# A decoder layer on eight cores: second norm interleaved, query bias by TensorE, halved Silu, loads in 2048-byte pieces

**Profiler page.** The page is one execution under the profiler, slowest core; times in us unless marked ns, Lnnn a source line. Parts: engine busy times, 40 slices in busy tenths (PEclk is TensorE's granted clock), DMA queues, the critical chain, the costliest instruction groups (busy, mean ns, idle before and its releaser), DMA issues.

```text
span 84.6 us, 3032 instructions; the slowest of 8 cores (83.4 to 84.7 us)
## 1 busy us (share of the span) xinstructions
PE 73.0 (86%) x1199; PEld 58.2 (69%) x1200; DVE 61.3 (72%) x266; ACT 53.7 (63%) x133; POOL 16.2 (19%) x54
## 2 busy tenths in 40 slices
PE   5999789998958899999769977999999979698850
PEld 5987457775936687768656957878888867496620
DVE  0620455877799999999977957699799467497950
ACT  2324798886796769999952335599888708606310
POOL 3370300810006000022004620000000006347200
PEclk9999999999999999999999999999999999999999
DMA  1799689998700002122200000000000000000001
GB/s 33 176 152 164 180 211 340 249 264 298 267 20 8 4 8 62 15 45 77 95 23 8 0 0 0 4 0 8 0 8 0 0 0 8 0 0 4 0 16 47
DMA packets 3931, 5.91 MB, mean 70 GB/s; under 512 B 1211, under 2 KB 2766, under 8 KB 3790
## 3 DMA queue, kind: packets, MB, share of 16 engines
q1 hardware_dynamic: 3550, 5.56, 25.0%
q10 hardware_dynamic: 368, 0.16, 0.8%
HBM read 5.45 MB, written 0.28 MB: 68 GB/s over the span
## 4 chain that ended last, share of the span: by engine, by line
DVE 33%; PE 32%; DMA 14%; SPq 10%; issue 4%; ACT 3%; DVEq 0%
DMA beta<-beta_scratch 8%; PE ps L387 7%; DMA beta_scratch<-bsig 6%; PE ps L569 5%; DVE yt L1080 5%; DVE pr_s L1071 5%; PE ps L557 5%; PE ps L546 4%; PE ps L582 3%; SPq L329 3%; DVE wt L1090 2%; PE ps L528 2%; DVE small L1038 2%; DVE wf L1088 2%; ACT pb L790 2%
## 5 line engine op out<-in xcount | busy, mean ns | idle before, releaser
L387 PE MATMUL ps<-ones 128*128 128x128 f32 x116 | 18.9, 308 | 1.0 <-DVE ones L969 1.0
L387 PEld LDWEIGHTS ps<-ones 128*128 128x128 f32 x116 | 16.6, 216 | 2.0 <-DVE ones L969 1.0
L790 ACT ACTIVATE pb<-sc,mx 128x128 f32<-128x128 f32 x32 | 10.1, 390 | 1.9 <-DVE mx L1188 1.8
L981 DVE SCALAR_TENSOR_TENSOR KQ<-feat 128x512 f32<-128x512 f32 x8 | 5.5, 692 | 7.5 <-ACT feat L690 7.5
L690 ACT ACTIVATE feat<-ps 128x512 f32<-128x512 f32 x16 | 8.4, 593 | 2.8 <-PE ps L380 2.8
L1188 DVE CUSTOM_DVE_ANT_0 sc<-ps,side_r,mq 128x128 f32<-128x128 f32 x32 | 9.0, 347 | 0.8 <-PE ps L546 0.8
L380 PE MATMUL ps<-xT,wqk_s 128*128 128x256 f32 x32 | 8.5, 404 | 1.0 <-DMA wqk_s<-in_wqk 0.6
L380 PEld LDWEIGHTS ps<-xT,wqk_s 128*128 128x128 f32 x32 | 5.8, 200 | 2.9 <-DMA wqk_s<-in_wqk 1.1
L800 ACT ACTIVATE pt<-ps 128x512 f32<-128x512 f32 x6 | 3.5, 591 | 3.9 <-PE ps L557 3.9
L460 PEld LDWEIGHTS ps<-xw_s,ctx_s 128*128 128x128 f32 x32 | 4.3, 191 | 2.0 <-issue 1.7
L1080 DVE TENSOR_TENSOR yt<-yt,pr_s 128x15 f32<-128x15 f32 (+11 forms) x33 | 5.3, 199 | 0.0
(11 more groups left out here) (167 smaller groups left out, 147.1 us busy)
## 6 DMA issues: line engine op xcount, KB each, us to landing
ctx_s<-in_ctxT SPq DMA_DIRECT2D x1, 1024.0 KB, 8.9
fw_f<-in_fw SPq DMA_DIRECT2D x1, 768.0 KB, 8.7
wqk_s<-in_wqk SPq DMA_DIRECT2D x2, 256.0 KB, 5.2
wqk_s<-in_wqk SPq DMA_DIRECT2D x1, 512.0 KB, 7.7
wv_s<-in_wv SPq DMA_DIRECT2D x1, 512.0 KB, 10.1
wo_s<-in_wo SPq DMA_DIRECT2D x1, 512.0 KB, 6.8
side_r<-side_scratch SPq DMA_DIRECT2D x2, 256.0 KB
tri_s<-in_tri SPq DMA_DIRECT2D x2, 128.0 KB, 8.5
```

Source lines behind the costliest of these rows:

```text
L387: nc.tensor.matmul(ps[:, k, 0:P], ones[:, :], ones[:, :], start=True, stop=True)
L790: last = nc.scalar.activation(pb[:, u % 2, i, :], sc[:, u % 2, i, :], ACT.Exp, bias=mx[:, u % 2, i:i + 1], scale=-1.0)
L981: nc.vector.scalar_tensor_tensor(out=KQ[:, u // PC, :, SLOTS[u % PC]].rearrange("p b a t -> p b (a t)"), in0=ex[:, u % 2, :].rearrange("p ...
```

**Timings so far.**

| | before |
|---|---|
| device time, median of 3 (lowest to highest) | 86.77 us (86.67 to 87.29) |
| profiled execution: its own time / span of its slowest core | 86.81 us / 84.7 us |
| granted TensorE clock, all cores | 0.994 to 1.000 |
| busy share: PE, DVE, ACT, POOL | 86%, 72%, 63%, 19% |
| DMA | 3931 packets, 5.91 MB |
| chain that ended last, share by engine | DVE 33%, PE 32%, DMA 14%, SyncE's queue 10%, issue 4%, ACT 3% |

**Computes.**

```python
x = x + fast_weight_attention(layernorm(x))          # 16 heads, key/query features, sigmoid(beta), own layer norm
x = x + cross_attention(layernorm(x), ctx, mask, bias)
    # Q = x @ WQ.T + WQ_b; K, V from ctx; T = Q K / sqrt(8) + bias, masked; softmax(T) V; @ WO.T + WO_b
x = x + ffn(layernorm(x))
    # gate = silu(bitlinear(x, w_gate)); up = bitlinear(x, w_up); bitlinear(gate * up, w_down)
```

**Patch.** Six edits. The steps of the two tiles' second norm are interleaved, and VectorE adds epsilon for both tiles. The query bias is a matmul of a diagonal matrix `qd` with ones, accumulated ahead of the projection, so that the copies only mask: VectorE does it in one product for each tile (all 4 heads of tile 0, 3 of tile 1) and ScalarE takes one head of tile 1. The second tile's transposition is issued ahead of the query matmuls of that tile and after only one of the first. `keep_warm` there falls from 8 and 1 + 1 to 4. Silu and its product are cut in halves of 256 columns. `wv`, `wo`, `fw` and `ctx` are loaded by 2, 2, 3 and 4 instructions of 2048 bytes per partition in place of one each.

```diff
-Q_ACT = (1, 2)
-EPS_DVE = ((0, 0), (0, 1), (2, 1))
+Q_ACT = (0, 1)
+EPS_DVE = ((0, 0), (0, 1), (2, 0), (2, 1))
...
-            sp.dma_start(wv_s[:, :], wv).then_inc(wv_in, 16)
+            for n in range(2):
+                sp.dma_start(wv_s[:, 512 * n:512 * n + 512], wv[:, 512 * n:512 * n + 512]).then_inc(wv_in, 16)
...
-            sp.dma_start(wo_s[:, :, :], wo).then_inc(wo_in, 16)
-            sp.dma_start(fw_f[:, :, :], fw).then_inc(fw_in, 16)
+            for n in range(2):
+                sp.dma_start(wo_s[:, 4 * n:4 * n + 4, :], wo[:, 4 * n:4 * n + 4, :]).then_inc(wo_in, 16)
+            for k in range(3):
+                sp.dma_start(fw_f[:, k, :], fw[:, k, :]).then_inc(fw_in, 16)
             sp.wait_ge(beta_sent, 16)
             sp.dma_start(beta[:, :, :], bass.AP(tensor=beta_dram.tensor, offset=0,
                                                 ap=[[T, P], [P * T, NC], [1, T]])).then_inc(beta_in, 16)
-            sp.dma_start(ctx_s[:, :], ctxT).then_inc(ctx_in, 16)
+            for n in CONTEXT:
+                sp.dma_start(ctx_s[:, 512 * n:512 * n + 512], ctxT[:, 512 * n:512 * n + 512]).then_inc(ctx_in, 16)
...
-            keep_warm(8, 1)
+            keep_warm(4, 1)
...
-            for j in range(TILES):
+            pe.wait_ge(qb_ready, 1)
+
+            def bias(j):
+
+                for n in range(1 - j, 2):
+                    nc.tensor.matmul(p_q[j][n], qd[:, :], ones[:, :], start=True, stop=False)
+
+            def turn_x1(j):
+
                 pe.wait_ge(x1n_ready, j + 1)
                 nc.tensor.transpose(p_x1T[j], x1n[:, j, :], id_s[:, :]).then_inc(x1T_full, 1)
-                keep_warm(1, 1)
+
+            def query(j, n):
+
                 pe.wait_ge(x1T_ready, j + 1)
-                for n in ((1, 0), (0, 1))[j]:
-                    nc.tensor.matmul(p_q[j][n], xw_s[:, 0, :], x1T[:, P * j:P * j + P], start=True, stop=True).then_inc(xq_full, 1)
+                nc.tensor.matmul(p_q[j][n], xw_s[:, 0, :], x1T[:, P * j:P * j + P], start=False, stop=True).then_inc(xq_full, 1)
+
+            bias(0)
+            turn_x1(0)
+            bias(1)
+            query(0, 1)
+            turn_x1(1)
+            query(1, 1)
+            query(1, 0)
             keep_warm(WARM, 1)
...
-            for j in range(TILES):
-                act.wait_ge(xq_full, (2, 3)[j])
-                for h in range(Q_ACT[j]):
-                    last = nc.scalar.activation(Qx[:, :, h, G8 * j:G8 * j + G8], p_q[j][0].rearrange("p (b t) -> p t b", t=T),
-                                                ACT.Identity, scale=qm[:, h:h + 1], bias=qb[:, h:h + 1])
-                last.then_inc(qx_act, 1)
+            act.wait_ge(xq_full, TILES + 1)
+            for h in range(Q_ACT[1]):
+                last = nc.scalar.activation(Qx[:, :, h, G8:2 * G8], p_q[1][0].rearrange("p (b t) -> p t b", t=T),
+                                            ACT.Copy, scale=qm[:, h:h + 1])
+            last.then_inc(qx_act, 1)
...
-                nc.scalar.activation(th[:, j, :], p_gate[j], ACT.Silu, scale=fq[:, j, 3:4]).then_inc(silu_done, 1)
+                for n in range(2):
+                    m = slice(2 * P * n, 2 * P * n + 2 * P)
+                    nc.scalar.activation(th[:, j, m], p_gate[j][:, m], ACT.Silu, scale=fq[:, j, 3:4]).then_inc(silu_done, 1)
...
-            nc.gpsimd.tensor_tensor(qb[:, :], qm[:, :], xc_s[:, 0:1].broadcast_to([P, HG]), ALU.mult).then_inc(qb_ready, 1)
+            nc.gpsimd.tensor_tensor(qd[:, :], id_s[:, :], xc_s[:, 0:1].broadcast_to([P, P]), ALU.mult).then_inc(qb_ready, 1)
...
+            def add_residual(j):          # the sum into xs, as before, without waiting for it
+            def second_stats(j, ready):   # bn_stats
+            def second_mean(j, ready):    # bn_aggr
+            def second_variance(j, ready):  # + epsilon, on VectorE
...
             for j in range(TILES):
                 dve.wait_ge(att_full, j + 1)
                 norm.append(row_stats(1, p_att[j], j))
-                if j == 0:
-
-                    dve.wait_ge(var_ready, norm[j])
-                    scale_rows(j)
+                dve.wait_ge(var_ready, norm[j])
+                scale_rows(j)
             dve.wait_ge(xs_biased, TILES)
-            norm1 = []
-            for j in range(TILES):
-                if j >= 1:
-                    dve.wait_ge(var_ready, norm[j])
-                    scale_rows(j)
-                dve.wait_ge(rstd_ready, norm[j])
-                link(nc.vector.scalar_tensor_tensor(out=xs[:, j, :], in0=xa[:, j, :], scalar=rstd[:, 1, j:j + 1],
-                                                    in1=xs[:, j, :], op0=ALU.mult, op1=ALU.add))
-                norm1.append(row_stats(2, xs[:, j, :], j))
+            sum0 = add_residual(0)
+            stats0 = second_stats(0, sum0)
+            sum1 = add_residual(1)
+            mean0 = second_mean(0, stats0)
+            stats1 = second_stats(1, sum1)
+            norm1 = [second_variance(0, mean0)]
+            mean1 = second_mean(1, stats1)
+            norm1.append(second_variance(1, mean1))
             for j in range(TILES):
                 normalise(2, x1n, xs, j, norm1[j]).then_inc(x1n_ready, 1)
             def take_queries(j):
-                dve.wait_ge(xq_full, (1, 4)[j])
+                dve.wait_ge(xq_full, j + 1)
                 dve.wait_ge(qb_ready, 1)
-                for h in range(Q_ACT[j], HG):
-                    last = nc.vector.tensor_scalar(Qx[:, :, h, G8 * j:G8 * j + G8], p_q[j][1].rearrange("p (b t) -> p t b", t=T),
-                                                   qm[:, h:h + 1], qb[:, h:h + 1], ALU.mult, ALU.add)
-                last.then_inc(qx_dve, 1)
+                lo = Q_ACT[j]
+                full = [P, T, HG - lo, G8]
+                nc.vector.tensor_tensor(Qx[:, :, lo:, G8 * j:G8 * j + G8],
+                                        p_q[j][1].rearrange("p (b t) -> p t b", t=T).unsqueeze(2).broadcast_to(full),
+                                        qm[:, lo:].unsqueeze(1).unsqueeze(3).broadcast_to(full), ALU.mult).then_inc(qx_dve, 1)
...
-                dve.wait_ge(silu_done, j + 1)
-                joined[j] = mark(nc.vector.tensor_tensor(hh[:, j, :], p_up[j], th[:, j, :], ALU.mult))
+                for n in range(2):
+                    m = slice(2 * P * n, 2 * P * n + 2 * P)
+                    dve.wait_ge(silu_done, 2 * j + n + 1)
+                    joined[j] = mark(nc.vector.tensor_tensor(hh[:, j, m], p_up[j][:, m], th[:, j, m], ALU.mult))
```

More of the change, by code:

```diff
@@ L132, in decoder_layer @@
         qm = sb("qm", [P, HG])
-        qb = sb("qb", [P, HG])
+        qd = sb("qd", [P, P])
         ones = sb("ones", [P, P])
@@ L462, in context_values @@
                 produced(mm, ("xv", n))
-            pe.wait_ge(wv_in, 16)
+            pe.wait_ge(wv_in, 32)
             values(0)
@@ L474, in _ @@
             values(3)
-            pe.wait_ge(wo_in, 16)
+            pe.wait_ge(wo_in, 32)
             pe.wait_ge(relu_done, PAIRS)
@@ L482, in _ @@
             pe.wait_ge(gram_dve, NQ + 1)
-            pe.wait_ge(ctx_in, 16)
+            pe.wait_ge(ctx_in, 64)
             pe.wait_ge(xw_in, 16)
@@ L534, in scores @@
                 if p == 0:
-                    pe.wait_ge(qx_act, TILES)
+                    pe.wait_ge(qx_act, 1)
                     pe.wait_ge(qx_dve, TILES)
@@ L738, in _ @@
                                                ACT.Copy), ("vo", k, e))
-            act.wait_ge(fw_in, 16)
+            act.wait_ge(fw_in, 48)
             for k in range(3):
@@ L1141, in scale_rows @@
                                                     in1=rows[:, 0, :], op0=ALU.subtract, op1=ALU.mult))
+            def add_residual(j):
+                dve.wait_ge(rstd_ready, norm[j])
+                return mark(nc.vector.scalar_tensor_tensor(out=xs[:, j, :], in0=xa[:, j, :], scalar=rstd[:, 1, j:j + 1],
+                                                           in1=xs[:, j, :], op0=ALU.mult, op1=ALU.add))
+            def second_stats(j, ready):
+                after(ready)
+                return mark(nc.vector.bn_stats(stats[:, 2, j, :], xs[:, j, :]))
+            def second_mean(j, ready):
+                after(ready)
+                return mark(nc.vector.bn_aggr(mv[:, 2, j, :], stats[:, 2, j, :]))
+            def second_variance(j, ready):
+                after(ready)
+                nc.vector.tensor_scalar(rstd[:, 2, j:j + 1], mv[:, 2, j, 1:2], LN_EPS, 1.0, ALU.add, ALU.mult).then_inc(var_ready, 1)
+                norms[0] += 1
+                return norms[0]
             drained(dve, ("rows",))
```

**Estimate beforehand.** The prediction took the path between the two attention stages, where nothing overlaps, and the loads and last part as where the change acts. Sum: 86.77 - 0.5 (queries) - 0.1 (halves) - 0.15 (loads) = 86.0 us, range 85.2 to 87.1.

**After the run.** Change in run time: -0.66%.

| | before | after |
|---|---|---|
| device time, median of 21 runs each, in turn on one chip | 87.18 us | 86.73 us |
| lowest of them | 86.28 us | 85.91 us |
| ratio after / before | | 0.9934, 95% interval 0.9906 to 0.9962 |
| solve's last transposition to VectorE's last instruction | 38.28 us | 37.66 us |

The kernel became 0.66% faster, 0.57 us at 86.77 us.

What follows compares the result with a forecast made beforehand.

Steps and rivals of the forecast that it cites:

- The query stage: Query matmuls and masked copies between the attention stages: one matmul ahead of tile 1, single products; 0.5 us off the path.
- The interleaved norm: Second norm before the query matmuls: gives nothing; tile 0's rows some 0.2 us later, tile 1's as before.
- Silu and product in halves: Last part: tile 1's product ends 0.3 us sooner, but idle matmuls fill TensorE's queue; 0.1 us gained.
- The loads: Beta's return behind wo and fw: up to 0.9 us sooner or about 0.5 us later; 0.15 us gain counted.
- The level: Starting time of the whole kernel from which the forecast gains were subtracted: 86.77 us.
- The strongest way to the other side: Beta delayed 0.5 us or more, tile 0's later rows costing 0.2 us, slower single products: 87.4 us; no separate chance.

**Why the prediction was right about the place and wrong about one term.**

The kernel gained 0.57 us (ratio 0.9934, interval 0.9906 to 0.9962). The main cause is the query stage: with that part alone, norm, Silu and loads as before, the scores started 0.68 us sooner behind the solve, and the kernel took 0.9896 of the time before (0.9849 to 0.9943). I had forecast 0.77 us. What failed is the term for the loads.

- **The query stage, forecast 0.5 us: right.** The single matmul ahead of tile 1's turn, VectorE starting after the first of tile 1's matmuls, and one product for three heads were to bring the scores forward by 0.5 us, the later tile 0 included. In the traces they start 7.97 us behind the solve's last transposition in place of 8.51, 0.54 us sooner. By the rows the parts are 0.14 us (the turn, less the later tile 0), 0.24 us (the wait for one matmul, not two) and 0.17 us (0.56 us of product in place of 0.73 us of two copies). ScalarE's one head ends last, 0.1 us behind the product, as forecast. Two small errors cancel: the turn gave 0.27 us, not 0.33, and tile 0 came 0.13 us later, not 0.2.
- **The interleaved norm, forecast to gain nothing and to bring tile 0 0.2 us later: right in what it costs, not in tile 1.** Tile 0's rows came 0.13 us later, tile 1's 0.14 us sooner, where I had said no sooner. With the steps put back in turn and all else as changed the scores started 7.83 us behind the solve, 0.14 us sooner than with the interleaving. TensorE must turn and project tile 0 before it turns tile 1, so tile 1's rows lie ready and their gain is worth nothing. Of the 0.68 us the query part can give, the interleaving takes 0.14 back.
- **Silu and product in halves, forecast 0.1 us: the size right, the way to it not.** With both whole again the stretch from the scores' start to VectorE's last instruction took 29.77 us, not 29.69. The product was to end 0.3 us sooner and ended 0.13 sooner: its wait for ScalarE fell only from 0.49 to 0.28 us, and two halves take 0.76 us, not 0.69. The 12 idle matmuls that I had named stand in TensorE's queue ahead of the transposition of tile 0's hidden rows; four others stand ahead of that of tile 1's and hold its start where it was, and the 0.08 us come from its running through in 0.60 us in place of 0.69.
- **The loads, counted as a gain of 0.15 us because VectorE waits for beta, which goes out to DRAM and comes back on SyncE's queue among them: this is the step that failed.** I had weighed up to 0.9 us sooner against 0.5 us later and booked a gain of 0.15 from that, without a row that showed pieces moving faster. The traces show none: from its issue beta's return took 5.86 us to land with whole loads and 5.94 with pieces. They show the other side: an added issue takes some 0.47 us of SyncE's queue, one of them stands ahead of the store of the sigmoid inputs, and that store left at 10.36 us in place of 9.66, and beta was first used at 21.54 us in place of 21.10 (means over five traces with pieces and three with whole loads, one execution each). Whether the kernel's time pays for that stays open. With the loads whole again and the rest as changed the kernel took 0.9858 of the time before (0.979 to 0.9926); on another chip the whole change took 0.988 (0.9789 to 0.9971) against 0.9896 for the query part with whole loads. Core spans compared on one chip gave -0.19, +0.11 and -0.24 us. The gain of the whole kernel, 0.57 us with an interval of about 0.33 to 0.82, is 0.05 us less than the 0.62 us by which the stretch behind the solve became shorter, so a small gain or loss in front of it is not excluded. A term without a row should have been zero with a wider range. Without it the sum is 0.6 us.
- **The level.** The sum started from 86.77 us, a median of three runs; beside the changed kernel's 21 runs the kernel before had 87.18. That is 0.41 of the 0.73 us by which 86.73 us stands above the forecast of 86.0, inside its range. The other 0.32 is a smaller gain: 0.45 us between the two medians, in place of 0.77.
- **The strongest way to the other side** (beta 0.5 us later from more issues, slower products, 87.4 us) came in its first part at most, as a tendency of 0.44 us in the traces, and not in its last (the later rows of tile 0, its middle part, are told above): the product of 512 columns took 0.69 us, and that of 384 took 0.56, where 0.55 was counted.

**What to carry to other kernels.**

When two tiles pass one after the other through a chain of engines, ask which tile's arrival lets the shared engine begin: here it is tile 0, so a change that trades 0.13 us of it for 0.14 us of tile 1 loses. The gain lay in what stands between a tile's arrival and the next stage: a matmul ahead of it in the queue, a wait for two results where one would do, and one instruction for each head. When a load is cut into pieces, count the added issues that stand ahead of each short transfer on the same queue, the store of a round trip too and not only its return. Measure a stage from an event in the same core's trace: here that resolves 0.05 us, where whole times gave an interval of 0.3% either way from 21 runs of each kernel.

**What the runs showed that I had not expected.**

The front of the kernel scatters more than the change moves. In one execution of the changed kernel the end of the solve differed by 1.8 us between cores (42.44 to 44.21 us), while all behind it agreed to 0.02 us. Part of it is when beta lands: of 64 cores in eight traces 24 waited for it. In the first profiled execution of the changed kernel core 5 waited 3.41 us; there the store of the sigmoid inputs left the queue at 12.62 us (9.97 on core 3), and the three pieces of `fw` behind it held the queue for 3.17 us (1.37 on core 3):

```profile
24.01 0.18 DVE L1032 TENSOR_SCALAR beta<-beta 128x32 f32<-128x32 f32 x1 [3.41 <-DMA beta<-beta_scratch]
```

Such a core may lose time twice. On core 5 TensorE had done its own work and its idle matmuls at 39.48 us and then did nothing for 3.59 us until the next result of the solve. Within that time its granted clock fell from 1.00 to 0.50, which is the lower of its two levels, 1.2 GHz, and it stayed there until after the matmuls that follow the solve:

```profile
43.07 1.94 PE L513 MATMUL ps<-VO,wt 128*32 128x128 f32 x32 [3.59 <-DVE wt L1112]
```

Busy time of the engines and granted clock by stretch, core 5 of that execution:

```profile
28.00:36.00 8.00, 7.38 (x157) 5.30 (x153) 7.69 (x35) 7.06 (x18) 1.25 (x3) 1.00 0.12 36
36.00:44.00 8.00, 4.41 (x47) 3.88 (x49) 7.90 (x54) 6.78 (x17) 1.21 (x2) 0.87 0.18 51
44.00:47.30 3.30, 3.30 (x30) 2.73 (x22) 2.07 (x6) 0.00 (x0) 0.00 (x0) 0.50 0.00 0
47.30:49.20 1.90, 1.90 (x34) 1.54 (x34) 0.54 (x3) 0.00 (x0) 0.01 (x1) 0.61 0.03 9
```

(The columns are the stretch and its length, then busy PE, PEld, DVE, ACT and POOL, granted clock, DMA share, GB/s.) From the solve's last transposition to tile 0's normalised rows that core took 6.30 us where the others took 4.67: 1.6 us lost on top of the late beta. A late solve alone does not do it. In the run with Silu and its product whole the solve of core 0 ended later still, at 46.40 us against 46.14, but TensorE did nothing for only 2.46 us before the same matmuls, and the clock stayed at 1.00:

```profile
36.00:44.00 8.00, 5.54 (x59) 4.63 (x61) 7.93 (x54) 7.84 (x19) 1.19 (x2) 1.00 0.22 61
```

Three more cores, with solves that ended at 45.38 to 45.84 us and TensorE busy for 5.81 to 7.05 us between 36 and 44, kept 1.00 too. That it is the TensorE without work that lowers the clock is still read from the order of events on one core, not shown by a run that changed it. The Trainium skill (TensorE: Matmul & The Clock Gate, Part 1: The HAM clock gate) has the clock pass either half or all of its pulses by how busy TensorE was; the 0.50 between 44.00 and 47.30 us agrees with the lower of the two.
